# The layer norm and the linear attention in one program, packed weights, and a clamp written as a maximum over pairs

### What does this kernel compute?

```
x = x + linear_attention(layernorm(x))
x = x + ffn(layernorm(x))
x = x + column_attention(layernorm(x))
x = x + ffn(layernorm(x))
```

```
# linear attention: 16 heads of 8 channels, 64 features per head
q, k, v = x Wq + bq, x Wk + bk, x Wv + bv          # in heads
qp = relu(q rw) + 1e-6 ; kp = relu(k rw) + 1e-6
kv = kp^T v
out = (qp kv) / (qp sum(kp) + 1e-6)
result = out Wo + bo

# ffn: two layers, each with local attention (8 heads of 64 channels) and a gated MLP
q = q / max(norm(q), 1e-12) * q_scale              # l2norm, and k in the same way
k = k / max(norm(k), 1e-12) * k_scale
...                                                # rotation, softmax in windows of 64, MLP
```

### What was edited?

The layer norm and the linear attention become one block: each engine runs its part of the second straight behind its part of the first. The linear weights are packed on the host into one array and come in two loads, of which the first (Wq, Wk, Wv) goes ahead of the later pieces of x; 25 loads do this before. GpSimd splits these weights into high and low parts, in place of VectorE. The first pair's queries are projected between the variances of the last two pairs, its keys and values right behind the last, each of the three to a bank of its own. The mask's cast, and that of the identity, move to a later place in VectorE's order.

In the local attention the clamp `max(sum, NORM_MIN)` of 16 sums is written as a reduction by maximum over 16 pairs: the sums go to the first column of each pair, and the second column holds NORM_MIN, set by GpSimd in each feed-forward block. The diff, cut to its core (the functions of the linear attention are otherwise moved and unindented; the old front_block had the same body in one block with its waits):

```diff
+def linear_weights(inputs):
+    get = lambda name: np.asarray(inputs["L0_attn_a_" + name])
+    w = [get("W" + k) for k in "qkvo"]
+    b = [get("b" + k) for k in "qko"]
+    rw = get("rw")
+    spread = np.zeros((P, 4 * A_F), np.float32)
+    for h in range(A_HEADS):
+        spread[h * A_DK:(h + 1) * A_DK, h % 4 * A_F:(h % 4 + 1) * A_F] = rw[h]
+    heads_of = (np.arange(P)[:, None] // A_F == np.arange(16)[None] // A_DK)
+    return np.concatenate(w + [np.stack(b, 1), heads_of, np.broadcast_to(get("bv")[None], (P, P)), spread], 1).astype(np.float32)
...
+def front_programs(K, A):
 
     S = K.s
     d = K.d
     cent = (K.pt[0], K.pt[1], K.sc[0], K.sc[1])
     var = (K.ss, K.ob)
     pair = lambda p: slice(p * PAIR, (p + 1) * PAIR)
-    masks = K.pa[:, 0, 0]
...
+    masks = K.rn[:, 0, 0]
+    def sync(sp):
+        x = d["L0_attn_a_x"].rearrange("b (u p) c -> p (b u) c", p=P)
+        sp.dma_start(K.ident[:], d["c_ident"]).then_inc(S.ident_in, 16)
+        for j in range(2):
+            sp.dma_start(K.tok[:, 4 * j:4 * j + 4, :], x[:, 4 * j:4 * j + 4, :]).then_inc(S.x_in[j], 16)
+        sp.dma_start(K.cent_w[:], d["c_cent"]).then_inc(S.cent_in, 16)
+        sp.dma_start(K.mean_w[:], d["c_mean"]).then_inc(S.mean_in, 16)
+        load_linear_weights(sp, K, A, 0)
+        for j in range(2, PAIRS):
+            sp.dma_start(K.tok[:, 4 * j:4 * j + 4, :], x[:, 4 * j:4 * j + 4, :]).then_inc(S.x_in[j], 16)
+        sp.dma_start(masks[:, 0:2 * P], d["c_mask"]).then_inc(S.mask_in, 16)
+        for r in range(2):
+            sp.dma_start(masks[64 * r:64 * r + 64, 2 * P:4 * P], d["c_mask"][64 - 64 * r:128 - 64 * r]).then_inc(S.mask_in, 16)
+        load_linear_weights(sp, K, A, 1)
...
+        clear_linear_tiles(pool, K, A)
+        split_linear_weights(pool, K, A)
+        for p in range(PAIRS):
+            pool.wait_ge(S.ln_hi, p + 1)
+            pool.tensor_tensor(K.LO[:, pair(p)], K.lnf[:, p % 2], K.HI[:, pair(p)].bitcast(F32), ALU.subtract).then_inc(S.ln_lo, 1)
...
+            if p + 3 < PAIRS:
+                turn(p + 3)
+            variance(p)
+            if p + 2 < PAIRS:
+                centre(p + 2)
+            if p == PAIRS - 2:
+                linear_query_key(pe, K, A, 0, 0)
+        linear_query_key(pe, K, A, 0, 1)
+        linear_values(pe, K, A, 0)
...
+        square(0)
+        for p in range(PAIRS):
+            if p + 1 < PAIRS:
+                square(p + 1)
+            inverse_root(p)
+            if p == PAIRS - 2:
+                linear_keep_query(act, K, A, 0)
...
+        for p in range(PAIRS):
+            if p + 3 < PAIRS:
+                take(p + 3)
+            normal(p)
+            if p == PAIRS - 2:
+                linear_first_keys(dve, K, A)
...
+    if j == 0:
+        dve.wait_ge(S.f_floor, n // DEPTH + 1)
+    dve.tensor_reduce(K.ss16[:, :, 0], K.sq.rearrange("p w (h d) -> p (w h) d", d=DH), AX.X, ALU.add).then_inc(S.f_ss, 1)
     dve.wait_ge(S.f_ss, TILES * n + j + 1)
     if j >= 1:
         dve.wait_ge(S.f_rn, TILES * n + j)
-    dve.tensor_scalar(K.ssc[:], K.ss16[:], NORM_MIN, None, ALU.max).then_inc(S.f_cl, 1)
+    dve.tensor_reduce(K.ssc[:], K.ss16[:], AX.X, ALU.max).then_inc(S.f_cl, 1)
...
+            pool.memset(K.ss16[:], NORM_MIN).then_inc(S.f_floor, 1)
...
+def load_linear_weights(sp, K, A, part):
...
+    if part == 0:
+        sp.dma_start(A.pack[:, 0:3 * P], d["c_linear"][:, 0:3 * P]).then_inc(S.a_win, 16)
+    else:
+        sp.dma_start(A.pack[:, 3 * P:], d["c_linear"][:, 3 * P:]).then_inc(S.a_in, 16)
+def split_linear_weights(pool, K, A):
+    S = K.s
+    pool.wait_ge(S.a_win, 16)
+    pool.tensor_copy(A.w_hi[:], A.w[:, 0:3]).then_inc(S.a_whi, 1)
+    pool.wait_ge(S.a_whi, 1)
+    pool.tensor_tensor(A.w_lo[:], A.w[:, 0:3], A.w_hi[:].bitcast(F32), ALU.subtract).then_inc(S.a_wlo, 1)
+def linear_split_product(pe, bank, lhs, rhs):
+    pe.matmul(bank, lhs[0], rhs[0], start=True, stop=False)
+    pe.matmul(bank, lhs[0], rhs[1], start=False, stop=False)
+    return pe.matmul(bank, lhs[1], rhs[0], start=False, stop=True)
+linear_bank = lambda K, g, w: K.proj[w] if g == 0 and w < 2 else K.pt[0]
+def linear_query_key(pe, K, A, g, w):
+    S = K.s
+    sl = slice(g * PAIR, (g + 1) * PAIR)
+    if w == 0:
+        pe.wait_ge(S.ln_lo, g + 1)
+    if g == 0:
+        pe.wait_ge(S.a_wlo, 1)
+        pe.wait_ge(S.xt_out, PAIRS - 1 + w)
+    elif w == 1:
+        pe.wait_ge(S.a_qk, 2 * g + 1)
+    else:
+        pe.wait_ge(S.a_v, g)
+    linear_split_product(pe, linear_bank(K, g, w)[:], (A.w_hi[:, w], A.w_lo[:, w]), (K.HI[:, sl], K.LO[:, sl])).then_inc(S.a_q, 1)
+def linear_values(pe, K, A, g):
+    S = K.s
+    if g == 0:
+        pe.wait_ge(S.ln_nrm, 5)
+    else:
+        pe.wait_ge(S.a_qk, 2 * g + 2)
+    for t in range(4):
+        ts = slice(g * PAIR + t * P, g * PAIR + (t + 1) * P)
+        mm = linear_split_product(pe, K.pt[0][:, t * P:(t + 1) * P], (K.HI[:, ts], K.LO[:, ts]), (A.w_hi[:, 2], A.w_lo[:, 2]))
+    mm.then_inc(S.a_q, 1)
+def linear_keep_query(act, K, A, g):
+    S = K.s
+    act.wait_ge(S.a_q, 3 * g + 1)
+    if g == 0:
+        act.wait_ge(S.a_in, 16)
+    if g >= 2:
+        act.wait_ge(S.a_fq, 8 * (g - 1))
+    act.activation(A.q[:, g % 2], linear_bank(K, g, 0)[:], ACT.Identity, bias=A.b[:, 0:1]).then_inc(S.a_qk, 1)
+def linear_first_keys(dve, K, A):
+    S = K.s
+    dve.wait_ge(S.a_q, 2)
+    dve.wait_ge(S.a_in, 16)
+    dve.tensor_scalar(A.k[:, 0], linear_bank(K, 0, 1)[:], A.b[:, 1:2], None, ALU.add).then_inc(S.a_qk, 1)
...
+            if g == 0 and x == 0:
+                pe.wait_ge(S.a_in, 16)
+                pe.wait_ge(S.ln_nrm, PAIRS)
...
+def linear_block(nc, K, A):
+    front, linear = front_programs(K, A), linear_programs(K, A)
+    with nc.Block() as block:
+        @block.sync
+        def _(sp):
+            front[0](sp)
+        @block.tensor
+        def _(pe):
+            front[1](pe)
+            linear[0](pe)
+        @block.vector
+        def _(dve):
+            front[2](dve)
+            linear[1](dve)
+        @block.scalar
+        def _(act):
+            front[3](act)
+            linear[2](act)
 
         @block.gpsimd
         def _(pool):
...
-        A.w = sb("w", [P, 4, P])
-        A.b = sb("b", [P, 3])
+        A.pack = sb("pack", [P, 5 * P + 3 + 16 + 4 * A_F])
+        A.w = A.pack[:, 0:4 * P].rearrange("p (k c) -> p k c", c=P)
+        A.b = A.pack[:, 4 * P:4 * P + 3]
+        A.hm = A.pack[:, 4 * P + 3:4 * P + 19]
+        A.bv = A.pack[:, 4 * P + 19:5 * P + 19]
+        A.bd = A.pack[:, 5 * P + 19:]
         A.eps = sb("eps", [P, 1])
-        A.bv = sb("bv", [P, P])
-        A.hm = sb("hm", [P, 16])
-        A.bd = sb("bd", [P, 4 * A_F])
...
```

More of the change, by code:

```diff
@@ new lines, in gpsimd @@
+    def gpsimd(pool):
+        pool.memset(K.eps[:], EPS_LN).then_inc(S.eps_set, 1)
+        pool.memset(K.ssb[:], SS_BIAS)
+        pool.memset(K.mhalf[:], -0.5)
+        pool.memset(K.rsb[:], float(20.0 * np.log(2.0)))
+        clear_linear_tiles(pool, K, A)
[3 more added lines that the diff above has]
+            pool.tensor_tensor(K.LO[:, pair(p)], K.lnf[:, p % 2], K.HI[:, pair(p)].bitcast(F32), ALU.subtract).then_inc(S.ln_lo, 1)
@@ new lines, in tensor, with turn, centre, variance @@
+    def tensor(pe):
+        def turn(j):
+            pe.wait_ge(S.x_in[j], 16)
+            if j >= 2:
+                pe.wait_ge(S.xt_out, j - 1)
+            for q in range(4):
+                mm = pe.transpose(K.proj[j % 2][:, q * P:(q + 1) * P], K.tok[:, 4 * j + q, :], K.ident[:])
+            mm.then_inc(S.xt_done, 1)
+        def centre(p):
+            pe.wait_ge(S.xt_out, p + 1)
+            if p >= 4:
+                pe.wait_ge(S.ln_nrm, p - 3)
+            pe.matmul(cent[p % 4][:], K.cent_w[:], K.X[:, pair(p)], start=True, stop=True).then_inc(S.ln_cent, 1)
+        def variance(p):
+            pe.wait_ge(S.ln_sq, p + 1)
+            if p >= 2:
+                pe.wait_ge(S.ln_log, p - 1)
+            pe.matmul(var[p % 2][:], K.mean_w[:], K.lnq[:, p % 2], start=True, stop=True).then_inc(S.ln_var, 1)
+        pe.wait_ge(S.ident_in, 16)
+        turn(0)
+        turn(1)
+        pe.wait_ge(S.cent_in, 16)
+        centre(0)
+        turn(2)
+        centre(1)
+        pe.wait_ge(S.mean_in, 16)
+        for p in range(PAIRS):
[8 more added lines that the diff above has]
+        linear_values(pe, K, A, 0)
@@ new lines, in scalar, with square, inverse_root @@
+    def scalar(act):
+        act.preload_act_table_set("natural_log_exp_and_others")
+        def square(p):
+            act.wait_ge(S.ln_cent, p + 1)
+            if p >= 2:
+                act.wait_ge(S.ln_var, p - 1)
+            act.activation(K.lnq[:, p % 2], cent[p % 4][:], ACT.Square).then_inc(S.ln_sq, 1)
+        def inverse_root(p):
+            act.wait_ge(S.ln_var, p + 1)
+            act.activation(K.lnl[:, p % 2], var[p % 2][:], ACT.Ln, bias=K.eps[:]).then_inc(S.ln_log, 1)
+            act.wait_ge(S.ln_log, p + 1)
+            if p >= 2:
+                act.wait_ge(S.ln_nrm, p - 1)
```

(179 more changed lines are left out.)

279 lines of the change are left out of this document (135 added, 144 removed).

### Where does the old version spend its time?

The page is one execution under the profiler, slowest core; times in us unless marked ns, Lnnn a source line. Parts: engine busy times, 40 slices in busy tenths (PEclk is TensorE's granted clock), DMA queues, the critical chain, the costliest instruction groups (busy, mean ns, idle before and its releaser), DMA issues. The chain is left out here.

```text
span 1798.6 us, 43507 instructions
## 1 busy us (share of the span) xinstructions
PE 1685.2 (94%) x15560; PEld 1095.7 (61%) x15560; DVE 1379.1 (77%) x2368; ACT 1307.2 (73%) x4474; POOL 1124.5 (63%) x1011
## 2 busy tenths in 40 slices
PE   7998899999989999999899999799999999999999
PEld 4664577775557777655344444477776556777655
DVE  4553999994779999556788887799995688999745
ACT  4444688887448888755899998688887537888863
POOL 3653899994479999612322220799996278999730
PEclk7999999999999999999899999999999999999999
DMA  2001111102101110201755551311102102110111
GB/s 65 2 2 44 38 26 31 26 19 65 39 20 41 31 25 20 54 15 24 132 92 101 101 95 25 78 26 31 26 19 55 50 1 54 26 31 20 43 30 41
DMA packets 68573, 74.80 MB, mean 42 GB/s; under 512 B 14260, under 2 KB 52360, under 8 KB 66312
## 3 DMA queue, kind: packets, MB, share of 16 engines
q1 hardware_dynamic: 68360, 72.03, 18.9%
HBM read 27.99 MB, written 10.49 MB: 21 GB/s over the span
## 5 line engine op out<-in xcount | busy, mean ns | idle before, releaser
L436 POOL TENSOR_TENSOR rsum<-pa,pb 128x512 f32<-128x512 f32 x256 | 325.4, 1291 | 55.1 <-DVE pa L354 41.2
L818 ACT ACTIVATE ffn_prob<-sc,ffn_nmax 128x128 f32<-128x128 f32 x928 | 326.7, 387 | 5.3 <-DVE ffn_nmax L735 5.3
L902 POOL TENSOR_TENSOR ffn_prob<-ffn_prob,ffn_rden 128x512 f32<-128x512 f32 x256 | 265.2, 1057 | 71.6 <-DVE ffn_rden L750 71.4
L445 POOL TENSOR_TENSOR rsum<-rsum,ffn_rnt 128x512 f32<-128x512 f32 x256 | 261.5, 1042 | 10.9 <-ACT ffn_rnt L840 8.6
L818 ACT ACTIVATION_READ_ACCUMULATOR ffn_prob<-sc,ffn_nmax 128x1 f32 x928 | 210.3, 227 | 0.0
L364 DVE TENSOR_TENSOR pb<-proj,ffn_tab 128x512 f32<-128x512 f32 x236 | 161.0, 682 | 59.0 <-ACT rn L406 58.4
L344 PE MATMUL pt<-ident,rsum 128*128 128x128 f32 x960 | 154.1, 284 | 15.1 <-POOL rsum L445 12.3
L344 PEld LDWEIGHTS pt<-ident,rsum 128*128 128x128 f32 x960 | 100.7, 141 | 96.6 <-ACT ffn_ptb L826 70.5
L735 DVE TENSOR_REDUCE ffn_nmax<-sc 128x4 f32<-128x512 f32 x232 | 148.4, 680 | 13.6 <-PE sc L632 10.4
L373 DVE TENSOR_REDUCE ffn_ss<-rn 128x16 f32<-128x1024 f32 x128 | 154.2, 1205 | 0.0
L642 PE MATMUL pt<-ident,ffn_prob 128*128 128x128 f32 x1024 | 143.5, 277 | 11.3 <-POOL ffn_prob L902 11.0
(11 more groups left out here) (284 smaller groups left out, 4356.2 us busy)
## 6 DMA issues: line engine op xcount, KB each, us to landing
ffn_v<-ffn_v SPq DMA_DIRECT2D x128, 128.0 KB, 2.3
column_ks<-qk_parts SPq DMA_DIRECT2D x64, 128.0 KB, 4.1
rn<-Y SPq DMA_DIRECT2D x32, 128.0 KB, 2.3
qk_parts<-column_hi SPq DMA_DIRECT2D x64, 64.0 KB, 1.9
qk_parts<-column_lo SPq DMA_DIRECT2D x64, 64.0 KB, 1.9
column_qs<-qk_parts SPq DMA_DIRECT2D x32, 128.0 KB
column_qs<-qk_parts SPq DMA_DIRECT2D x64, 64.0 KB
rn<-Y SPq DMA_DIRECT2D x32, 127.5 KB, 2.4
```

Source lines behind the costliest of these rows:

```text
L436: pool.tensor_tensor(K.sm[:, r, w], K.m1[:, r, w], K.m2[:, r, w], ALU.add).then_inc(S.f_sum, 1)
L445: pool.tensor_tensor(heads(K.sm[:, r, w]), heads(K.sm[:, r, w]), K.rnt[:, r, w * HEADS:(w + 1) * HEADS].unsqueeze(2).broadcast_to([P, HEAD ...
L818: ins = act.activation(K.prob[:, r, e, k], score_banks(i)[e][:, tokens(k)], ACT.Exp, bias=K.nmax[:, r, e, k:k + 1], accum_out=K.den[:, r, ...
L902: pool.tensor_tensor(K.prob[:, r, e], K.prob[:, r, e], K.rden[:, r, e].unsqueeze(2).broadcast_to([P, 4, P]), ALU.mult).then_inc(S.f_pn, 1)
```

### What were the times without the change?

| what | value |
|---|---|
| median of 3 runs | 1802.2 us (1801.31 to 1807.66) |
| the profiled execution's own time | 1800.36 us |
| its span | 1798.6 us |
| TensorE busy | 1685.2 us (94%) |
| VectorE busy | 1379.1 us (77%) |
| ScalarE busy | 1307.2 us (73%) |
| GpSimd busy | 1124.5 us (63%) |
| granted TensorE clock, 20 to 25, 25 to 30, 30 to 45, 45 to 50, and 50 to 60 us | 1.00, 0.69, 0.50, 0.76, 1.00 |
| reduction of squares to 16 sums (L373), 128 times | 1197 to 1214 ns, median 1205 ns |
| clamp of the 16 sums (L377), 128 times | 174 to 1322 ns, median 289 ns |

### Did it help?

The kernel now needs 1.3% less time.

The changed kernel takes 1779.6 us as the median of 5 runs (1778.1 to 1789.3), against 1802.2 us before in the same session (1801.3 to 1807.7). The medians differ by 22.6 us. The ratio, estimated apart from them, is 0.9866, with a 95% interval of 0.9849 to 0.9883; on 1802.2 us that is 24 us, or 21 to 27.

A forecast was written before the change was run, and what follows sets the result against it. TensorE was taken to bound the kernel, busy for 1685 of 1798.6 us; about 12 us at the seam and 8 us from its waits in the local attention make 20 us, giving 1782 us, range 1773 to 1792.

The forecast's parts named there:

- the seam: Between layer norm and linear attention: the first feature maps start near 29 us, 9 to 9.5 us earlier; about 12 us in sum.
- The cost set down for the weights' load ahead of x: At the kernel's start: the first weight load ahead of the later pieces of x costs perhaps 0.7 us.
- The clock term: First pair's feature maps: TensorE no longer idles, so its clock, 0.50 from 30 to 45 us, stays up; 3 us more.
- The clamp's mechanism: Local attention: the clamp's old form, 1.31 us, waits for GpSimd and a reduction doesn't; it should take about 0.2 us.
- The clamp's worth: Local attention: a quicker clamp shortens TensorE's waits for the normalised softmax and the scaled queries and keys; 8 us.
- a third of both waits, 8 us: TensorE in local attention: a third won of its waits for normalised softmax, 11.0 us, and scaled queries and keys, 12.3 us.
- The strongest way to the other side: GpSimd's split and the early load delay the norms by the seam's saving, and the reduction waits too: 1806 us.

### Why was the prediction right?

It forecast 1782 us (1773 to 1792), 12 us of gain at the seam and 8 in the attention layers. Measured were 1779.6 us, and the two parts by themselves 12 and 12 to 13 us.

**The main cause of the gain is two independent pieces of TensorE's waiting.** With the merged front and the old clamp the time is 0.9931 of before; with the new clamp alone, on the old front, it is 0.9929; both together 0.9866, where the product is 0.9860. On 1802 us each part is worth 12 to 13 us, with an uncertainty of 4 to 6 us.

**The seam was forecast right in its sum.** The step was that the first pair's projections fit beside the last norms, and that no barrier stands behind them. The first feature map moved from 38.29 to 26.80 us, 11.5 us; the forecast said 29, since it gave the projections some 4 us behind the last variance, while they took from 22.13 us, before that variance, to 26.2, and the values' twelve small matmuls only 1.5 us. The cost set down for the weights' load ahead of x, 0.7 us, doesn't show: the last norm's product starts at 25.96 us, 0.6 earlier than before. The end of the linear attention moved by 14.0 us (last cast of values 140.98 to 127.00), and of these 12.9 were left at the first clamp of the next block. That this is so close to the 12 of the forecast is partly luck: the start was put 2 us too low, and 1.1 us got lost behind the seam.

The 1.1 us go with the clock. From the last cast of values to the first clamp it takes 45.7 us in the four kernels whose profiled execution has 3.4 us at the lower clock there, the kernel before among them; 46.7 to 46.8 in the three that have 6.8, the changed kernel among them; and 48.4 in the one that has 10.2.

**What each of the seam's changes is worth is known only in part.** With a barrier put back between the norms and the linear attention, and everything else as changed, TensorE waited 2.70 us at it, and the first pair's values came 1.8 us later. At the end of the linear attention it was 4.8 us, since the clock fell too; the whole kernel, 1783.5 us at a ratio of 0.987, is not told apart from the changed one at 0.9866. So the merging by itself is not shown to save time. With the first pair's projections moved behind the last norm and through one bank, in one block, the end of the linear attention came 6.0 us later, 3.3 of them with the lower clock. That kernel still keeps 8.0 of the 14.0 us. What gives these was not separated further, but one piece of it can be read off: before, VectorE's casts of the mask and the identity and its split of the weights stood ahead of the barrier, from 27.94 to 30.41 us, and TensorE left it at 30.72 us; with this work moved away and a barrier put back it left at 28.97.

**The clock term was right in size and wrong in its certainty.** The forecast said 3 us, because TensorE would no longer idle. From the first pair's cast of values to the second's it was 13.53 us before, with the clock at 0.50, and is 10.92 now at 1.00: 2.6 us. These are the casts on VectorE's timeline before the change:

```profile
38.40 0.69 DVE L1421 TENSOR_TENSOR linear_v<-pt,linear_bv 128x512 f32<-128x512 f32 x1 [7.98 <-PE pt L1246]
51.93 0.69 DVE L1421 TENSOR_TENSOR linear_v<-pt,linear_bv 128x512 f32<-128x512 f32 x1 [0.20 <-PE pt L1246]
```

And after it:

```profile
27.03 0.68 DVE L1462 TENSOR_TENSOR linear_v<-pt,linear_pack 128x512 f32<-128x512 f32 x1
37.95 0.69 DVE L1462 TENSOR_TENSOR linear_v<-pt,linear_pack 128x512 f32<-128x512 f32 x1 [0.20 <-PE pt L1248]
```

But with the same instructions in the seam, in a kernel that differs from the changed one only in the attention layers (old clamp, the softmax's reciprocals ahead of it), the clock did fall to 0.50 for 6.8 us, and the same distance was 12.81 us; with the old clamp put back it stayed at 1.00. So this term comes in some executions and not in others, and what makes the clock fall stays open.

**The clamp's mechanism was right.** The forecast took it that the scalar form waits for GpSimd and a reduction doesn't. With the old clamp, in the kernel before and in the changed kernel with it put back, 118 of 128 clamps ended 0.03 to 0.04 us behind a sum of GpSimd (in one stalled tile 240.71 us, and the sums 240.68), and the 10 others took 174 to 176 ns. So not only the stalls of 1.3 us in 24 tiles are waits (the forecast had every fourth tile), but also the usual 0.29 us. As a reduction over pairs the clamp took 185 to 190 ns in all 128 tiles, though it reads twice as many numbers, and in 114 of them a sum of GpSimd ran all the while. The 128 clamps together fell from 61.9 to 23.8 us, by 38.1. This is in line with the Trainium skill, page "SBUF — State Buffer", section "Who interferes with whom", which says that VectorE and GpSimd share a pair of ports under an exclusive lock, that a tensor_scalar can enter the modes that need it when its operands meet their conditions, and that a tensor_reduce on trn2 never does; the trace agrees, with 1.31 us against 0.19.

**The clamp's worth was put too low.** The term that was mis-sized is "a third of both waits, 8 us": by itself the new clamp gained 12 to 13 us. Compared with the changed kernel with its old clamp put back, the wait for the normalised softmax fell from 10.9 to 2.8 us, three quarters of it, and the wait for the scaled queries and keys from 15.2 to 12.4, a fifth. In the pair of before and after the second fall doesn't show (12.3 and 12.4), because in the first layer of the kernel before the clock was at its lower level twice, for 3.4 us each (190.8 and 201.0 us), and TensorE, slower, waited there for 4.7 us in place of 7.6; the layer took 222.1 us either way.

What links the clamp to TensorE is the instruction behind it: with the slow clamp kept (1.11 us in a stalled tile) and only the softmax's reciprocals placed ahead of it, the two waits were 2.0 and 13.2 us, and the kernel took 1780.3 us, against 1793.5 with the slow clamp and the old order on the same chip. So the norms' own path, from the clamp to the scaled queries and keys, had room for the slow clamp. A stall of 1.1 us also delays little: the clamp ends with GpSimd's own sums, and GpSimd, which was busy until then, then waits only 0.22 us for the reciprocals. So 38.1 us of VectorE's time gave back only what TensorE had waited for.

By stages, in the two pairs that differ by the clamp alone, the gain is 1.7 to 2.0 us in layers 2 and 4, and 1.9 to 3.3 in layers 1 and 3; which of these goes with the clock. With the reduction, layers 1 and 3 took 218.8 us in two kernels, and 220.1 to 220.2 us in two others, the changed one among them, whose clock was at 0.50 for 3.4 us some 18 to 20 us after the layer's first clamp. In the same way the gap between two layers took 77.2 to 77.5 us in 11 cases of 16, all at the upper clock throughout, and 78.7 to 79.0 us in 5, all with 3.4 us at the lower clock, so the 1.5 us ahead of layer 4 go with the clock. The gap ahead of layer 4 had this stretch in all four kernels with the slow clamp and in none of the four with the reduction; whether the clamp brings it about, one execution of each doesn't show.

**The strongest way to the other side**, 1806 us by held-up norms and a reduction that waits too, had neither of its conditions: the norms end earlier, and no clamp of 128 was over 190 ns.

### What carries over to other kernels?

When a tiny instruction on VectorE has a median of 0.29 us and a longest of 1.3 us, lay its end beside GpSimd's ends: if they agree, either write it in a form that doesn't wait, or move what others need ahead of it; both gave some 12 to 13 us here. Value it by the waits of the engine that bounds the kernel, and ask which instruction behind the slow one that engine waits for, since the one that is slow need not be the one that is needed. At a seam between two stages, look at what each engine still has to do ahead of the barrier, and at the order and the banks of what comes first behind it: here the barrier alone cost 1.8 us and the later order with one bank some 2.7, without the clock's part, and 8 of the 14 us stayed when order and banks were put back. And compare the granted clock of a stage before a difference of 1 or 2 us in it is laid to the change.

### What did the runs show of the hardware that was not expected?

- TensorE's granted clock fell to 0.50 (its lower level, 1.2 GHz) in one execution, at 29.6 us, and stayed at 1.00 in another with the same instructions at that place and the same waits of TensorE ahead of it (0.56 and 0.77 us). In the kernel before with twelve matmuls more behind its last variance it fell near 39.7 us, 4.6 us after 10.5 us of work without a gap, where TensorE had waited 1.06 and 0.78 us for ScalarE's casts in between. In the changed kernel with the first pair's projections moved behind the last norm it fell at 27.9 us, where no wait of TensorE had been over 1.41 us since its wait of 4.3 us for the first piece of x.
- The low stretch at the seam lasted 20.5 us in the two kernels with the old front as it was, 10.2 us in three of the experiments, 6.8 us in one, and was absent in the changed kernel and with its old clamp put back. The kernel loses less than half of it: with 6.8 us at the lower level the first pair took 1.9 us longer. Elsewhere 3.4 us more at the lower level went with 1.1 us behind the linear attention and with 1.1 to 1.5 us in a layer or a gap. In some layers it cost nothing: in layer 1 before the change TensorE was low twice, for 3.4 us each, and the layer took 222.1 us, as it did at the upper clock throughout with the old clamp put back.
- The start of the column attention, in code that is the same everywhere, took 408.6 to 419.7 us between the same two clamps, following the clock. One look at a kernel is then uncertain by some 10 us, nearly half of what this change brings.
